# Choosing experts beside the output projections instead of beside a head

### What is the reference?

```python
# B, T = (4, 1024) tokens of 256, context of 154 rows, 16 heads of 64, 8 experts with 1024 hidden columns
x = x + cross_attention(ctx_1024, layernorm(x), ...)   # queries from x, keys and values from context and x
# then a mixture of experts on z = layernorm(x):
gate_logits = einsum('btd,de->bte', z, Wg) + bg
gate_scores = softmax(gate_logits, axis=-1)
top1_idx = argmax(gate_scores, axis=-1)
top1_mask = one_hot(top1_idx, 8)
top1_weight = sum(gate_scores * top1_mask, axis=-1, keepdims=True)
h = silu(einsum('btd,edh->bteh', z, W1) + b1)
o = einsum('bteh,ehd->bted', h, W2) + b2
x = x + sum(o * top1_mask[..., None], axis=2) * top1_weight
```

### What was edited?

The choice of batch b no longer stands beside head 12 of the next batch but in the next batch's `put_out`, one part behind each token tile; the exponential follows ScalarE's copy of tile 1, and the store of the statistics goes out at tile 5. The instructions are the same, and so is the last batch's choice.

```diff
 CHOICE_PARTS = 9
-CHOICE_STEPS = [0, 1, 2, 4, 5, 6, 7, 8, 9]
-POWERS_STEP = 2
+POWERS_TILE, WEIGHED_TILE = 1, 5
...
-def chosen_beside(h):
-
-    return h // H - 1 if h >= H and h % H == GATED_FROM + NT else None
...
 # sync engine, head(h)
-                if h > 0 and chosen_beside(h - 1) is not None:
-                    b = chosen_beside(h - 1)
-                    sp.wait_ge(gate.weighed, b + 1)
-                    sp.dma_start(stat_rows(x2_dram, b), gate.stat[:, b * NT:b * NT + NT, :]).then_inc(gate.stat_stored, 16)
 # sync engine, put_out(b)
                     if t >= 1:
                         store(t - 1)
+                    if t == WEIGHED_TILE and b >= 1:
+                        sp.wait_ge(gate.weighed, b)
+                        sp.dma_start(stat_rows(x2_dram, b - 1), gate.stat[:, (b - 1) * NT:b * NT, :])\
+                            .then_inc(gate.stat_stored, 16)
 # ScalarE, head(h)
-                    if j == POWERS_STEP and chosen_beside(h) is not None:
-                        gate.power(act, chosen_beside(h))
 # ScalarE, put_out(b)
+                    if t == POWERS_TILE and b >= 1:
+                        gate.power(act, b - 1)
                     if t >= 2:
                         deviation(b, t - 2)
 # VectorE, head(h)
-                    if j in CHOICE_STEPS and chosen_beside(h) is not None:
-                        gate.choose(dve, chosen_beside(h), CHOICE_STEPS.index(j))
 # VectorE, put_out(b)
                     if t >= 1:
                         for chunk in steps[t - 1]:
                             consume(chunk)
+                    if b >= 1 and t < CHOICE_PARTS:
+                        gate.choose(dve, b - 1, t)
                     if b == B - 1 and 0 <= t - 2 < NT:
                         inverse(b, [t - 2])
                         normalise_rows(b, t - 2)
```

### Where does the old version spend its time?

How to read it: one execution, slowest core, us unless ns; L and a number is a source line. 1 busy time by engine, 2 the same in 40 slices (tenths; PEclk the granted TensorE clock), 3 DMA queues, 4 the chain that set the end, 5 groups by cost and what they waited for, 6 DMA issues and landing times. The chain is left out here.

```text
span 2208.0 us, 63023 instructions
## 1 busy us (share of the span) xinstructions
PE 2021.2 (92%) x25468; PEld 1367.9 (62%) x25468; DVE 1632.3 (74%) x3111; ACT 1472.4 (67%) x1831; POOL 1421.1 (64%) x803
## 2 busy tenths in 40 slices
PE   2799999999999999999999999999999997679997
PEld 2266666667666666667666665676666655556675
DVE  7677777776778888867788888767888883645554
ACT  4277777775777777666777776657777767245664
POOL 3088887783787887755777787738878777022332
PEclk9699999999999999999999999999999998889999
DMA  4122222222222222222222222222222221271110
GB/s 164 37 52 53 63 53 60 60 52 53 64 52 57 58 52 52 53 51 66 60 60 53 53 52 53 47 70 52 63 53 53 60 48 33 92 295 39 43 43 26
DMA packets 127504, 137.92 MB, mean 62 GB/s; under 512 B 45537, under 2 KB 92309, under 8 KB 126069
## 3 DMA queue, kind: packets, MB, share of 16 engines
q1 hardware_dynamic: 123477, 124.49, 21.9%
q0 software_dynamic: 3744, 9.39, 1.4%
HBM read 53.06 MB, written 26.15 MB: 36 GB/s over the span
## 5 line engine op out<-in xcount | busy, mean ns | idle before, releaser
L693 POOL TENSOR_TENSOR probs_split<-probs,probs_split 128x1024 f16<-128x1024 f32 x576 | 1222.6, 2134 | 380.5 <-ACT probs_split L778 379.5
L771 ACT ACTIVATE probs<-score 128x1024 f32<-128x1024 f32 (+1 forms) x640 | 655.5, 1024 | 414.4 <-PE score L1060 403.3
L915 DVE TENSOR_REDUCE max_parts<-aux 128x1 f32<-128x512 f32 x1024 | 682.7, 688 | 97.4 <-PE aux L1060 89.0
L778 ACT ACTIVATE probs_split<-score 128x1024 f16<-128x1024 f32 (+1 forms) x640 | 652.6, 1020 | 0.0
L1154 PE MATMUL acc<-values,probs_split 128*128 128x65 f16 x5120 | 555.5, 193 | 7.6 <-POOL probs_split L693 7.4
L1158 PE MATMUL acc<-values,probs_split 128*128 128x64 f16 x4608 | 520.4, 194 | 0.0
L1159 PE MATMUL acc<-values,probs_split 128*128 128x65 f16 x4608 | 518.3, 192 | 0.0
L1154 PEld LDWEIGHTS acc<-values,probs_split 128*128 128x128 f16 x5120 | 464.5, 97 | 65.5 <-POOL probs_split L693 11.1
L1060 PE MATMUL aux<-k_high,q_both 128*128 128x512 f16 (+1 forms) x1536 | 462.6, 335 | 44.6 <-DVE values L911 20.5
L1060 PE MATMUL score<-q_both,k_high 128*128 128x512 f16 (+1 forms) x1280 | 486.7, 380 | 9.5 <-DMA q_max<-max_row 7.2
L1060 PE MATMUL score<-q_max,k_low 65*128 65x512 f16 (+1 forms) x1280 | 489.4, 382 | 0.0
(11 more groups left out here) (166 smaller groups left out, 2267.3 us busy)
## 6 DMA issues: line engine op xcount, KB each, us to landing
k_high<-raw SPq DMA_DIRECT2D x128, 147.2 KB, 2.5
q_both<-raw SPq DMA_DIRECT2D x128, 128.0 KB, 2.5
piece_in<-in_L_ffn_W SPq DMA_DIRECT2D x64, 256.0 KB, 3.2
halves<-piece_out SPq DMA_DIRECT2D x128, 128.0 KB, 2.4
k_low<-raw SPq DMA_DIRECT2D x64, 147.2 KB, 2.4
q_max<-raw SPq DMA_DIRECT2D x64, 128.0 KB, 2.5
w<-halves SPq DMA_DIRECT2D x16, 512.0 KB
w<-halves SPq DMA_DIRECT2D x8, 1024.0 KB
```

What stands on the lines that cost most here:

```text
L693: nc.gpsimd.tensor_tensor(out=low[0:r, :], in0=prob(h, j)[0:r, :], in1=high[0:r, :], op=ALU.subtract)\
L771: nc.scalar.activation(prob(h, j)[0:r, :], score[j % 2][0:r, :], ACT.Exp, scale=SCALE)\
L778: nc.scalar.activation(halves(h, j)[0][0:r, :], score[j % 2][0:r, :], ACT.Exp, scale=SCALE)\
L915: nc.vector.tensor_reduce(max_parts[g % 2][:, t, c:c + 1], bank[:, :], AX.X, ALU.max)\
```

### What were the times without the change?

| what | us |
|---|---|
| time, median of 3 runs | 2211.45 |
| the profiled execution's own time | 2209.7 |
| its span in the profile | 2208.0 |
| TensorE (PE) busy | 2021.2 (92%) |
| VectorE (DVE) busy | 1632.3 (74%) |
| ScalarE (ACT) busy | 1472.4 (67%) |
| GpSimd (POOL) busy | 1421.1 (64%) |
| head 28, with the choice of batch 0 | 33.33 |
| head 44, with the choice of batch 1 | 33.21 |
| head 60, with the choice of batch 2 | 32.36 |
| head 30, without gate or choice | 25.70 |

### What was expected?

TensorE was taken to set the pace around the change. Three heads giving back 7.6 + 7.5 + 6.7 = 21.8 us, less 1.4 us for the last part, gave 20.4 us, hence about 2191 us, range 2186 to 2198.

### What happened to the run time?

Faster: a run takes 0.73% less time than it did.

The changed kernel takes 2195.95 us (median of 4 runs, 2195.24 to 2197.34) against 2211.04 us before (4 runs, 2209.53 to 2211.83): 15.1 us less, a ratio of 0.9927 with a 95% interval of 0.9915 to 0.9939. The profiled execution spans 2193.4 us against 2208.0 us.

A forecast was written before the change was run, and what follows sets the result against it.

The forecast's parts named there:

- The main cause: Heads carrying the choice: it stretches one by 7.63 us, VectorE emptying auxiliary banks late, small links held up beside GpSimd.
- The size of the gain from the heads: Three heads of 33.33, 33.21 and 32.36 us, against 25.70, give back 7.6 + 7.5 + 6.7 = 21.8 us.
- The projections have room for a part: Output projections' token tiles: a part of 0.45 us fits in VectorE's 0.97 us idle before each subtraction.
- ScalarE's exponential: In the output projections: small, and falls before the table changes.
- The last part: Behind the last projection tile: three links of some 0.75 us, charged 0.7 us after two batches; room expected in the last batch.
- the smaller terms: Outside the heads' gain: 1.4 us charged for the last part after two batches, other moved work expected to fit.
- The rival: Heads are long for a reason that stays, like granted clock 0.95, and parts lengthen projections: about 2215 us; slower: 0.01.
- The rival's other half: Output projections: each of 24 parts lengthens the projections' circle by 0.15 us.

The follow-up runs named there:

- order inside the projections: Changed kernel with the last batch's normalisation ahead of the choice's part and a part's closing wait moved to the next part's start: 2194.17 us, ratio 0.9917.

### Why was the prediction right, and where its terms were off?

**The main cause: right.** The kernel is 15.1 us faster because the three heads that carried the choice are no longer stretched. With the choice beside it, head 28 took 33.33 us, and 26.12 us once the choice stood in the projections; heads 44 and 60 fell from 33.21 and 32.36 us to 26.11 us each. Most of that stretch was VectorE's small links being held up behind GpSimd's 2.13 us subtractions: with the choice left beside the head and only GpSimd's instructions cut from 1024 to 8 columns, head 28 took 27.76 us. So 5.57 of its 7.21 us were the hold, and 1.64 us what the links cost at their own length. That the same cut gives the head nothing by itself shows in the changed kernel with it: 26.12 us again. In the projections, where the choice stands now, GpSimd does nothing for 37 us, and no link was held. The prediction named this (a 128x64 link of 2.14 us beside a head, 0.22 us with GpSimd idle), but its sum used only the heads' lengths.

The Trainium skill, page "SBUF — State Buffer", section "Who interferes with whom", says that a VectorE instruction with two SBUF inputs contends with a GpSimd instruction that reads SBUF, that the later one is blocked until the first has finished, and that reductions are exempt on this chip. The trace agrees: the 128x64 link that started 0.07 us after a GpSimd subtraction ended 0.08 us after it, and a reduction that started in the middle of a subtraction took 0.21 us.

**How the hold becomes a head's length.** TensorE fills two auxiliary banks in turn, and VectorE empties them; a link held 2 us in that order makes the next bank late. TensorE's matmuls waited 3.2 us in head 28 for maxima that VectorE took late, and no longer after the change. All the waits listed fell by 3.7 us, though, and the head by 7.21 us: the other half stands in the profile as TensorE busy, in head 28 partly at a lower clock, and how it divides isn't shown. It isn't a matter of VectorE's total load: with the choice spread over heads 28 to 31, VectorE was busy 23.07 us in a head that takes 25.00 us without it, and that head still took 28.12 us. The four heads took 108.70 us before, 107.95 us with the choice spread, 103.48 us with it spread and GpSimd's instructions short, 101.83 us in the changed kernel.

**The size of the gain from the heads: 21.8 us forecast, 19.5 us in the traces.** The step that failed was to take head 30's 25.70 us as what a head without the choice takes. Heads 28, 44 and 60 come right behind the last head with a gate and take 26.1 us without the choice (why they take more isn't shown), and the head behind each (24.67 us before, 25.0 to 25.1 us after) had been giving 0.3 to 0.4 us back. That makes 3 x 0.42 + 1.08 = 2.3 us.

**The projections have room for a part: nearly.** The forecast was that 0.45 us of links fit in 0.97 us of idle time, at no cost. They fit, with 0.61 to 0.95 us left, but in batches 1 and 2 four tiles each came 0.07 us later, at 3.62 us instead of 3.55. Not the links did that but the wait of VectorE for its own last link with which a part ended: with it put at the start of the next part the period was 3.55 us again. These 0.3 us are most of what the projections of batches 1 and 2 cost, which is 0.47 and 0.35 us with the head behind. ScalarE's exponential (0.25 us) did fall before the table load, as forecast. Why a wait that has long been met delays the next subtraction by some 0.07 us is not shown.

**The last part: charged in the wrong place.** The forecast charged 0.7 us for it behind the projections of batches 1 and 2 each, 1.4 us in all. There the next head's first maxima came 0.8 us late, and by the second they had caught up: that cost next to nothing. In the last batch, where I expected room, its three links stood ahead of the normalisation for the last gates, and the stretch from the last residual sum to the last logit grew from 6.07 to 6.85 us. With the normalisation ahead of the part (and the wait moved) it was 5.82 us. So the 1.4 us charged came near the 1.6 us found (0.8 in the projections of batches 1 and 2, 0.8 here) by luck: two other costs made them up.

**What is left.** Heads, the projections of batches 1 and 2, and the last part make -19.5 + 0.8 + 0.8 = -17.9 us; measured were -15.1 us, the interval reaching from -13.5 to -18.8 us. Of the 5.3 us by which the forecast gain of 20.4 us was too high, 2.3 are thus the heads, 0.2 the smaller terms, and 2.8 are left; the range took them in. In the two profiled executions, which differ by 14.6 us, the rest lies almost all where both kernels run the same program, or where TensorE's clock rose later: +2.0 us up to the end of head 27, +0.5 us at head 54, +0.8 us in the last projections' first tile (its 24 matmuls took 3.41 us at a granted clock of 0.81 before, 4.24 us at 0.65 after). These places scatter from run to run. In the profiled executions of all seven kernels, which run the same program up to there, head 27 ended between 863.62 and 866.91 us, and the same 24 matmuls of batch 0 took 3.39 to 4.54 us (last section); head 54 took 26.71 us in three of the seven and 27.17 to 27.26 us in four. The kernel before was at or near the short end each time. So I take the rest for scatter: on another occasion the kernel before took 2212.85 us, and the changed kernel with GpSimd's instructions short beside those three heads, which stayed at 26.12 us, took 2195.72 us, 17.1 us less. That no systematic cost is left isn't shown.

**The rival** was that the heads were long for a reason that stays, such as the granted clock of 0.95 in head 28. It isn't so: head 60 took 32.36 us at a granted clock of 1.00, and after the change all three are at 1.00. The lower clock accompanied the waits in heads 28 and 44, and those two were 0.9 us longer than head 60. With GpSimd's instructions short, head 28 was at 1.00 too, the choice still beside it. The rival's other half, 0.15 us more for each part in the projections, was half that at four tiles a batch, and nothing once the wait was moved.

### What carries over to other kernels?

Small VectorE instructions with two SBUF inputs, and copies between SBUF tiles, cost beside a busy GpSimd what GpSimd's instruction (here subtractions of 2.13 us with both inputs in SBUF) has left to run, not their own 0.2 us. Put them where GpSimd is idle; spreading them over more of the same stretch hardly helps, for each held one delays the hand-over behind it. When a stretch is freed, compare it with one in the same place of the pattern, count the neighbour that had been catching up, and put the moved part behind whatever the next engine waits for.

### What did the runs show of the hardware that was not expected?

The granted clock falls to 0.50 (1.2 of 2.4 GHz) at the start of every batch's projections, where TensorE stands still until VectorE's and ScalarE's work between its transposes is done (for 1.85 and 2.46 us before the transposes of 973.65 and 977.78 in batch 1), and the moment of its return differs from run to run in identical code. One window of 1 us in batch 1's projections of the kernel before (columns as in the rows of before):

```profile
978.00:979.00 1.00, 1.00 (x6) 1.00 (x6) 0.00 (x0) 0.00 (x0) 0.00 (x0) 0.50 0.00 0
```

The first tile's 24 matmuls of batch 0's projections, where no kernel of this study differs, before and after:

```profile
525.59 3.39 PE L1060 MATMUL aux<-wo,att_cols 128*128 128x256 f16 x24
```

```profile
526.24 4.36 PE L1054 MATMUL aux<-wo,att_cols 128*128 128x256 f16 x24
```

In the five experiments they took 4.54 (choice spread), 4.36 and 3.43 (GpSimd's instructions short, choice beside the head and moved), 4.05 (order inside the projections) and 3.46 us (spread, and short). The end of head 7, up to which all kernels are the same, came between 314.43 and 316.93 us in the seven profiled executions. A single trace is thus good to some 3 us in the span. Most heads are far steadier: head 28 without the choice took 26.12 us in all three kernels that moved it, and head 30, where nothing was added to it, 25.70 to 25.72 us. Not every head is: head 54 took 26.71 to 27.26 us.
